# A new order of the steps in the queues of four engines, in a fused attention and expert kernel

**Profiler page.** The page is one execution under the profiler, slowest core; times in us unless marked ns, Lnnn a source line. Parts: engine busy times, 40 slices in busy tenths (PEclk is TensorE's granted clock), DMA queues, the critical chain, the costliest instruction groups (busy, mean ns, idle before and its releaser), DMA issues.

```text
span 188.4 us, 4321 instructions; the slowest of 8 cores (185.8 to 188.4 us)
## 1 busy us (share of the span) xinstructions
PE 171.3 (91%) x1532; PEld 147.4 (78%) x1532; DVE 152.1 (81%) x426; ACT 86.8 (46%) x215; POOL 65.2 (35%) x94
## 2 busy tenths in 40 slices
PE   7789956599999999999999999999999999999793
PEld 7779856488787888878979897789878877878682
DVE  0689999967997998999999998988978887815562
ACT  2088899428746624647244135153331433252250
POOL 5002389964695113323332135114124121210200
PEclk9999999759999999999999999999999999999999
DMA  6899994000000000000000000000000000000000
GB/s 165 168 310 292 307 295 162 3 0 3 0 2 3 0 5 0 0 3 0 0 5 2 3 0 0 3 0 0 5 0 0 0 0 3 0 5 0 0 0 28
DMA packets 4116, 8.36 MB, mean 44 GB/s; under 512 B 512, under 2 KB 1920, under 8 KB 3840
## 3 DMA queue, kind: packets, MB, share of 16 engines
q1 hardware_dynamic: 4096, 8.10, 14.5%
HBM read 7.96 MB, written 0.13 MB: 43 GB/s over the span
## 4 chain that ended last, share of the span: by engine, by line
PE 53%; DVE 22%; issue 14%; ACT 3%; DMA 3%; POOL 3%; DVEq 0%; SPq 0%; POOLq 0%; ACTq 0%
PE EX L1148 18%; PE KB L1210 6%; PE TT L1037 4%; PE EX L1014 4%; DVE wout_f L1683 3%; DMA wqkv_f<-in_wqkv 3%; PE TT L1186 3%; PE GB L1262 2%; DVE we_lo L1769 2%; PE GB L973 2%; PE TT L1090 2%; PE TT L1025 1%; DVE we_f L1747 1%; DVE pr L1563 1%; POOL we_f L427 1%
## 5 line engine op out<-in xcount | busy, mean ns | idle before, releaser
L1683 DVE SCALAR_TENSOR_TENSOR wout_f<-hb,gates,wout_f 128x256 f32<-128x256 f32 x62 | 31.6, 509 | 4.9 <-ACT wout_f L687 1.4
L679 ACT ACTIVATE hb<-EX 128x512 f32<-128x512 f32 x35 | 20.7, 595 | 26.1 <-PE EX L1148 26.0
L1148 PE MATMUL EX<-we_hi,x_hi 128*128 128x512 f32 x70 | 24.0, 424 | 0.7 <-issue 0.5
L1148 PE MATMUL EX<-we_lo,x_hi 128*128 128x512 f32 x70 | 22.1, 396 | 0.0
L1148 PE MATMUL EX<-we_hi,x_lo 128*128 128x512 f32 x70 | 22.0, 395 | 0.0
L1148 PEld LDWEIGHTS EX<-we_hi,x_lo 128*128 128x128 f32 x70 | 13.1, 188 | 3.2
L1148 PEld LDWEIGHTS EX<-we_lo,x_hi 128*128 128x128 f32 x70 | 13.1, 188 | 3.1
L374 POOL TENSOR_TENSOR wqkv_f<-qk,lam_k 128x256 f32<-128x256 f32 x7 | 5.6, 793 | 24.5 <-ACT lam_p L565 14.0
L1148 PEld LDWEIGHTS EX<-we_hi,x_hi 128*128 128x128 f32 x70 | 11.4, 189 | 2.8 <-issue 1.9
L406 POOL TENSOR_TENSOR rs_f<-var_f,mhalf 128x1 f32<-128x1 f32 x9 | 5.5, 612 | 22.5 <-DVE var_f L1617 22.5
L1014 PE MATMUL EX<-qT,kT 32*128 32x128 f32 x128 | 10.2, 302 | 2.8 <-DVE state_a L1551 2.8
(11 more groups left out here) (272 smaller groups left out, 486.4 us busy)
## 6 DMA issues: line engine op xcount, KB each, us to landing
we_f<-in_wexp SPq DMA_DIRECT2D x2, 1024.0 KB, 14.6
wqkv_f<-in_wqkv SPq DMA_DIRECT2D x2, 384.0 KB, 5.1
rw<-in_rows SPq DMA_DIRECT2D x1, 644.0 KB, 16.7
xs<-in_x SPq DMA_DIRECT2D x1, 640.0 KB, 9.7
sbd<-in_wlast SPq DMA_DIRECT2D x2, 256.0 KB, 7.6
kT<-in_wlast SPq DMA_DIRECT2D x2, 256.0 KB, 8.6
c<-in_cst SPq DMA_DIRECT2D x1, 266.5 KB, 6.7
xs<-in_x SPq DMA_DIRECT2D x1, 256.0 KB, 7.3
```

The costliest lines, as they stand in the source:

```text
L679: act.activation(hb[:, g, :], EX[:, g % 2, :], ACT.Gelu_apprx_tanh).then_inc(f_gelu, 1)
L1148: last = pe.matmul(EX[:, g % 2, :], h[:, P * k:P * k + P], w[:, k, group(g)], start=(k == 0 and i == 0), stop=(k == KH - 1 and i == 2))
L1683: dve.scalar_tensor_tensor(out=acc[:, e % 2, :], in0=h, scalar=gates[:, e:e + 1], in1=acc[:, (e + 1) % 2, :], op0=ALU.mult, op1=ALU.add).t ...
```

**Old kernel.**

| | before |
|---|---|
| time, median of 3 executions | 189.94 us (189.36 to 191.74) |
| span of the profiled execution, slowest core | 188.4 us (185.8 to 188.4 over the cores) |
| TensorE, matmuls busy | 171.3 us, 91% |
| VectorE busy | 152.1 us, 81% |
| ScalarE busy | 86.8 us, 46% |
| GpSimd busy | 65.2 us, 35% |
| TensorE idle from 0 to 40 us | 9.0 us |
| TensorE idle from 40 to 170 us | 3.7 us |
| TensorE idle from 170 us to the end | 4.4 us |

**Computes.**

```python
x = x + attn_a(layernorm(x))   # 16 heads, chunks of 128 tokens, decaying state, ternary weights
x = x + ffn(layernorm(x))      # 8 experts 256x256, the best two weighted, then a 256x256 product
x = x + attn_b(layernorm(x))   # 16 heads, chunks of 64 tokens, products of two projections
x = x + ffn(layernorm(x))

# attn_a, for each chunk of 128 tokens
scores = einsum("bhtd,bhsd,hts->bhts", q, k, mask)      # mask holds exp(-s * distance)
intra  = einsum("bhts,bhsd->bhtd", scores, v)
cross  = einsum("bhtd,ht,bhde->bhte", q, lam_t, S)
S      = lam_T * S + einsum("bhtd,ht,bhte->bhde", k, lam_rev, v)

# ffn
gates = top-2 softmax of (x @ router_w + router_b)
out   = sum over 8 experts of gates[e] * gelu(x @ expert_w[e] + expert_b[e])
out   = out @ out_w + out_b
```

**Change tried.** The lists of steps of the four engines are put into another order. No step is added, removed or given to another engine, and the steps themselves are as before. The diff, cut to the opening stage of each list and to the closing part:

```diff
 # GpSimd
             pad_values()
             decayed_k(0)
-            norm_weights()
             decayed_k(1)
             decayed_k(2)
             own_heads(0)
+            norm_weights()
             own_heads(1)
+            causal_decay()
+            expert_differences(0)
+            own_heads(2)
+            decayed_k(3)
+            expert_differences(1)
+            expert_lo(0)
             unit_channel()
-            expert_differences(0)
-            expert_differences(1)
-            expert_differences(2)
-            causal_decay()
-            decayed_k(3)
-            own_heads(2)
-            expert_differences(3)
...
 # ScalarE
+            exp_table()
             scaled_weights(1)
-            exp_table()
             scaled_weights(2)
             hi_h(0)
             ternary(1)
             ternary(2)
+            token_decays()
             hi_h(1)
             evac_qkv(0)
-            token_decays()
             decays(0)
...
             hi_b(6)
+            root_table()
             hi_b(7)
             state_moments()
             copy_values(7)
-            root_table()
...
 # TensorE
-            state_products(1)
+            state_products(2)
             fold(1)
-            state_products(2)
+            project(3)
             scores(0)
-            project(3)
             turn_qk(3)
             state_products(3)
             heads(0)
             turn_h(4)
             scores(1)
             project(4)
+            sums(0)
             project_out(0)
-            sums(0)
...
             project_k(7)
+            keep_clock(1)
             values_b(7)
...
             turn_a(8)
+            mix_out(8)
             keep_clock(1)
-            mix_out(8)
...
 # VectorE
             statistics(0)
+            mean_magnitude(0)
             mean_h(0)
+            scaled_weights(0)
+            centred(0)
             variances(0, 1)
-            mean_magnitude(0)
-            scaled_weights(0)
-            value_scales(0, 1, 0)
-            centred(0)
             clipped_weights(0)
...
             add_state(2)
-            ternary(3)
             folded_lo(1)
             mask(0, 0)
+            mask(0, 1)
             expert_differences(0)
+            add_state(3)
             expert_differences(1)
-            mask(0, 1)
-            router_differences()
-            add_state(3)
             expert_differences(2)
             lo_h(4)
             lo_z(0)
...
```

More of the change, by code:

```diff
@@ L503, in _ @@
+            root_x(0)
+            expert_lo(1)
+            decayed_k(5)
+            biased_x(0)
+            own_heads(4)
+            norms(1)
+            expert_lo(2)
+            expert_lo(3)
+            decayed_q(3)
+            root_x(1)
+            biased_x(1)
+            norms(2)
             own_heads(5)
-            biased_x(1)
-            root_x(1)
             decayed_k(6)
-            norms(2)
             root_x(2)
+            root_b(0)
+            biased_x(2)
             decayed_q(4)
-            root_b(0)
+            norms(3)
@@ L511, in _ @@
             own_heads(6)
[L512 to L515, removed]
             root_x(3)
             norms(4)
+            decayed_q(5)
             biased_x(3)
             root_b(1)
+            decayed_q(6)
+            root_x(4)
+            root_b(2)
             keys(0)
-            root_x(4)
             biased_x(4)
-            root_b(2)
             norms(5)
+            root_x(5)
             keys(1)
+            root_b(3)
+            norms(6)
@@ L753, in _ @@
             ternary(2)
+            token_decays()
             hi_h(1)
             evac_qkv(0)
-            token_decays()
             decays(0)
+            evac_qT(0)
             hi_h(2)
             evac_qkv(1)
+            evac_kT(0)
             folded_hi(0)
             evac_qkv(2)
-            evac_kT(0)
+            decays(1)
             hi_h(3)
+            evac_qT(1)
+            evac_qT(2)
             evac_kT(1)
             evac_kT(2)
-            evac_qT(0)
-            evac_qT(1)
-            evac_qT(2)
             folded_hi(1)
-            decays(1)
+            evac_qkv(3)
+            evac_qT(3)
             expert_hi(0, 0)
-            gelu_table()
-            evac_qkv(3)
+            expert_hi(0, 1)
+            evac_kT(3)
             expert_hi(1, 0)
-            evac_kT(3)
-            expert_hi(1, 1)
[L777 to L783, removed]
+            squares_o(0)
+            hi_h(4)
+            hi_z(0)
+            evac_qkv(4)
+            evac_kT(4)
+            expert_hi(1, 1)
             expert_hi(1, 2)
@@ L857, in _ @@
             hi_x(5)
-            hi_b(3)
[L859 to L864, removed]
+            hi_z(6)
+            squares_o(6)
+            gelu(5, 0)
+            tanh(5)
+            hi_a(4)
+            gelu(5, 1)
+            gelu(5, 2)
+            first_share(5)
+            gelu(5, 3)
+            hi_b(3)
             squares_o(7)
+            hi_x(6)
             hi_z(7)
-            hi_x(6)
-            gelu(5, 3)
+            tanh(6)
+            hi_a(5)
             gelu(6, 0)
-            tanh(6)
+            hi_b(4)
             gelu(6, 1)
-            hi_a(5)
             first_share(6)
-            hi_b(4)
             gelu(6, 2)
+            hi_x(7)
             gelu(6, 3)
-            hi_x(7)
             hi_b(5)
@@ L1283, in _ @@
             warm_up(2)
+            warm_up(10)
             sum_magnitudes(0)
-            warm_up(10)
+            warm_up(4)
             turn_h(0)
@@ L1320, in _ @@
             project(5)
+            sums(1)
             turn_x(0)
+            project_out(1)
             turn_qk(5)
-            sums(1)
+            state_products(5)
             experts(0, 0)
+            experts(0, 1)
+            inter(2)
             router(0)
-            state_products(5)
-            project_out(1)
-            experts(0, 1)
+            turn_h(6)
             experts(0, 2)
             experts(0, 3)
-            inter(2)
-            turn_h(6)
             heads(2)
@@ L1336, in _ @@
             project(6)
+            project_out(2)
+            router(1)
+            sums(2)
+            turn_qk(6)
             experts(1, 0)
-            router(1)
-            project_out(2)
-            sums(2)
             experts(1, 1)
+            experts(1, 2)
+            inter(3)
             state_products(6)
-            experts(1, 2)
             turn_a(0)
-            turn_h(7)
-            turn_qk(6)
             experts(1, 3)
             mix_out(0)
-            inter(3)
+            turn_h(7)
             heads(3)
@@ L1354, in _ @@
             experts(2, 0)
+            project_out(3)
+            turn_b(0)
+            router(2)
             sums(3)
-            project_out(3)
-            router(2)
+            turn_qk(7)
             experts(2, 1)
@@ L1384, in _ @@
             project_k(1)
+            experts(4, 0)
             state_b(0)
-            experts(4, 0)
-            project_out(5)
-            turn_b(2)
             router(4)
             sums(5)
+            turn_b(2)
+            project_out(5)
             experts(4, 1)
+            experts(4, 2)
+            inter(6)
             turn_a(3)
-            project_k(2)
[L1394 to L1399, removed]
-            sums(6)
-            project_out(6)
-            scores(7)
-            router(5)
-            turn_b(3)
[L1405 to L1409, removed]
+            experts(4, 3)
+            mix_out(3)
+            heads(6)
+            scores(7)
+            turn_x(5)
+            project_k(2)
+            state_b(1)
+            router(5)
+            experts(5, 0)
+            project_out(6)
+            sums(6)
+            turn_a(4)
+            experts(5, 1)
+            experts(5, 2)
+            mix_out(4)
+            experts(5, 3)
+            turn_b(3)
             inter(7)
             heads(7)
-            mix_out(4)
-            experts(5, 3)
             turn_x(6)
             project_k(3)
+            experts(6, 0)
+            state_b(2)
+            router(6)
+            project_out(7)
             sums(7)
-            project_out(7)
-            router(6)
-            experts(6, 0)
+            turn_a(5)
             experts(6, 1)
             turn_b(4)
-            turn_a(5)
-            state_b(2)
             experts(6, 2)
+            mix_out(5)
             experts(6, 3)
-            mix_out(5)
+            project_k(4)
+            turn_x(7)
             state_b(3)
-            turn_x(7)
-            project_k(4)
-            router(7)
             experts(7, 0)
             turn_b(5)
+            router(7)
             experts(7, 1)
@@ L1845, in _ @@
             statistics(4)
+            magnitudes(2)
             mean_h(3)
-            magnitudes(2)
-            statistics(5)
[L1849 to L1852, removed]
-            statistics(6)
[L1854 to L1858, removed]
+            variances(1, 4)
+            value_scales(1, 4, 1)
+            mean_magnitude(1)
```

(265 more changed lines are left out.)

134 lines of the change are left out of this document (57 added, 77 removed).

**Forecast.** Past 40 us the kernel was taken as bound by TensorE; gains of 1.0, 2.0 and 1.0 us in the opening, with 0.5 gained and 0.5 lost later, sum to 4.0: 189.9 becomes 185.9 us, range 183.0 to 189.6.

**Effect.** Run time went down by 1.3%.

The changed kernel takes 187.84 us as a median of 4 executions (186.95 to 190.09), against 189.97 us for the kernel before in 4 executions. The ratio is 0.9869 with a 95% interval of 0.9823 to 0.9915: faster by 1.3%, about 2.5 us.

The account below looks back on a forecast made before the run.

Parts of the forecast that it names:

- the steady part: After 40 us, TensorE nearly always busy: small waits there and in the closing part give 0.5 us, new ones take 0.5.
- the opening: First 40 us, with TensorE idle for 9.0 us waiting for other engines: where the change was expected to act.
- table load: Opening, ScalarE: exp table loaded before the first scaling of weights, not between two, while ScalarE waits anyway; 1.0 us gained.
- the mask: Opening, VectorE: two expert differences moved behind the first mask's second half, which TensorE's first heads await; 2.0 us gained.
- the clock: 36 to 40 us, TensorE: shorter waits recover half of what full clock would save there; 1.0 us gained.
- strongest way to end slower: First experts: preparation pushed back on VectorE and GpSimd arrives late, 3 us net loss, 193 us; over 2% slower given 0.06.

**Why the prediction was right in its direction and wrong in its reason.**

The main cause of the measured gain is that TensorE waits less often between its steps in the steady part. From the start of the eighth projection to the transposes of tile 6 (some 74 to 125 us) the kernel before takes 52.84 us and the changed one 51.14 for the same matmuls. Each kernel with the old order throughout this stretch took 52.3 to 52.9 us in its median core, and each with the new order 51.1 to 51.2, whatever stood ahead of it; TensorE's granted clock was full throughout this stretch in all eight kernels. The stretch of 16 us ahead of it gives 1.0 us more. What follows gives 0.7 on a core that keeps its clock (54.8 against 54.1 us). With the old order put back in the middle alone the last transposes came 1.8 of the 2.6 us later. In the time of the slowest core that run showed 188.8 us, a ratio of 0.9900 against 0.9869, 0.6 us of the 2.5 with intervals that overlap, while the median core over all executions fell back by 1.5 us, from 184.15 to 185.6. So the cause is shown for the ordinary core; how much of the time of the slowest core it carries is not settled.

- The forecast was 185.9 us, from 189.9, with a range of 183.0 to 189.6. It took 187.84 us, a gain of about 2.5 us where 4.0 was said. The direction and the range held, and the even chance of over 2% did not come in. That the time lay inside the range is in good part luck, as most of the gain was made where nothing net was forecast.
- The step that failed is that the opening is where the change acts. It was credited with 4.0 us: 1.0 for ScalarE's table load, 2.0 for the mask, and 1.0 for the clock. At the third heads, some 58 us in, the median core of the changed kernel is not ahead of the old one (58.03 us against 57.43), and with the new order in the opening alone the kernel took 190.94 us against 190.24, though the place where the two orders meet costs some 0.9 us there.
- The table load (1.0 us forecast, 1.23 in the old chain of waits) did leave its place between the two scalings. Nothing came of it, for the first projection starts at 12.68 us before and at 12.74 us after the change. The new order put ten warm-up products ahead of the sum that the scalings need. Putting the sum first again moved it 1.9 us and the first projection not at all, since the warm-up products still stand ahead of the transposes that it needs.
- The mask was forecast to give 2.0 us, priced by its own neighbours, the 1.84 and 1.10 us that stood between its halves. Its first half moved as well, from 30.83 to 33.91 us, because its scores now stand behind a projection that waits for VectorE. There VectorE had spent 2.53 us on an operation that takes 0.47 us elsewhere. So the first heads started at 36.3 us instead of 36.0 in the slowest core. Still the move is worth about 1.0 us of the time, as putting the two differences back gave 189.31 us: the heads come 1.4 us later, which an ordinary core makes up, while three of eight cores fell to half clock a second time and ended later. What was forecast as a gain on the path is a gain in how seldom the slowest core loses its clock.
- The clock was forecast to give 1.0 us, half of what full clock would save of the 4.0 us that ran at a share of 0.50. The time at half clock in the opening did shrink: eight cores of the kernel before spent 3.4 or 6.8 us in it, five of the changed kernel 3.4 us and three none. Between the slowest cores of the two kernels, with 6.8 and 3.4 us of it, the third heads come 0.7 us earlier (58.51 us against 59.22); the median core gained nothing by it. What was not forecast at all is that two of eight cores of the changed kernel fell to half clock for 3.4 us near 171 to 177 us, where none did before. Their last stretch takes 55.7 us instead of 54.1, so this fall costs a core some 1.5 us, and it hit the core that ended last.
- The steady part was put at nothing net, 0.5 us gained and 0.5 lost, because TensorE was busy for 19.89 of 20 us. That busy time hid waits. In one place 1.23 us passed from the start of a state product to that of the experts behind it, where the same product in the new order is followed by the next step after 0.68 us (114.08 to 114.76 us), so some 0.55 us was a wait, and the profile called 0.21 of it idle. On the whole the stretch of 53 us became 1.7 us shorter by the new order.
- The strongest way to end slower, late expert preparation at 193 us, did not come about. The first experts start at 50.9 us in the median core of the changed kernel, against 49.1, and that is made up by the eighth projection (73.88 us against 74.24).

**What to carry to other kernels.**

Where matmuls stand close, take the room left on TensorE from the distance between the starts of its steps, compared with the shortest distance that the same step shows, and price a move by a later point behind which both orders have done the same work, not by the length of what was moved. In a list carried out in order, keep a step that ends a long chain (here the tanh of the routing) from standing ahead of what another engine needs, and put independent matmuls between two steps that share a bank. Where the slowest of several cores sets the time, a delay that the median core makes up can still cost time, where it brings a few cores to a lower clock.

**What the runs showed of the hardware that was not expected.**

VectorE's 0.47 us operation took 2.53 us, from 26.26 to 28.79 us, beside a GpSimd operation from 26.16 to 28.51 us. In the kernel before an expert difference of VectorE, which takes 0.68 us elsewhere, took 1.84 us from 31.96 us on, beside GpSimd's same operation, which ran from 30.88 to 33.25 us. The Trainium skill, page "GPSIMD Engine Reference", section "8. Key points", says that GpSimd shares its SBUF interfaces with VectorE and contends with VectorE instructions that have two SBUF inputs; by that rule, the trace agrees. In the traces of all eight kernels VectorE's operation took 2.52 to 2.53 us in each of the 48 records that overlap this GpSimd operation and 0.46 to 0.49 in each of the 309 that overlap none, and beside some other GpSimd operations it took no longer either. No run here moved that GpSimd operation alone, so the cause is well supported and not shown.

The ScalarE table load that the change moved took 1.28 us in the timeline of the kernel before:

```profile
9.86 1.28 ACT L553 ACT_TABLE_LOAD   x1
```

The granted clock differed between cores that ran the same program in the same execution. With the two expert differences put back between the halves of the first mask, core 0 had 0.62 and 0.52 from 36 to 40 and 40 to 44 us where core 4 had 1.00 in both. In the 8 us before, TensorE was busy for 5.3 us on either (2.34 and 2.98, 2.63 and 2.67 in the two halves), and both had been below full clock there (0.77 and 0.80, 0.69 and 0.88). Why one core falls again and another doesn't was not settled, here as near 171 to 177 us.

How often a core fell went with the order of the opening. Counted over the kernels with the whole new opening, whether or not the sum stood first and whatever order followed, 11 of 240 core records show a mean clock under 0.985, against 101 of 216 of the kernel before.
